# The channel mix in fp32 on two row tiles, in place of high and low fp16 halves

**Profiler page.** How to read it: one execution, slowest core, us unless ns; L and a number is a source line. 1 busy time by engine, 2 the same in 40 slices (tenths; PEclk the granted TensorE clock), 3 DMA queues, 4 the chain that set the end, 5 groups by cost and what they waited for, 6 DMA issues and landing times.

```text
span 768.9 us, 20128 instructions
## 1 busy us (share of the span) xinstructions
PE 684.8 (89%) x6571; PEld 506.4 (66%) x6571; DVE 636.6 (83%) x1159; ACT 503.4 (65%) x962; POOL 573.7 (75%) x420
## 2 busy tenths in 40 slices
PE   1249999999999999989999999999999999999962
PEld 1137776677777776667677776677777776677730
DVE  5625889889999999979999999988988988977761
ACT  2133466777777776767777776776777776666764
POOL 3654778888888888888888888888888888854362
PEclk9998999999999999999999999999999999999985
DMA  3332323343233332343333322334333333231001
GB/s 71 73 84 65 85 56 80 97 99 88 76 99 97 95 84 73 94 103 72 92 97 95 95 78 77 99 99 98 70 96 94 95 89 77 63 99 55 21 20 42
DMA packets 46500, 62.35 MB, mean 81 GB/s; under 512 B 19039, under 2 KB 34871, under 8 KB 46391
## 3 DMA queue, kind: packets, MB, share of 16 engines
q1 hardware_dynamic: 46151, 60.94, 31.5%
q10 hardware_dynamic: 240, 0.05, 0.1%
HBM read 44.62 MB, written 16.35 MB: 79 GB/s over the span
## 4 chain that ended last, share of the span: by engine, by line
PE 37%; POOL 28%; DVE 16%; issue 11%; DMA 2%; SPq 1%; ACT 1%; POOLq 1%; DVEq 0%; ACTq 0%
PE mixp L460 8%; PE inva L473 7%; PE invb L478 7%; POOL st L1070 6%; POOL st L1035 6%; DVE zl L845 4%; PE misc L574 4%; DVE gmix L856 4%; POOL tcen L1057 3%; POOL tsq L1053 3%; DVE qpix L917 3%; DVE st L937 3%; PE misc L533 2%; POOL zpix L1066 2%; POOL xcen L1047 2%
## 5 line engine op out<-in xcount | busy, mean ns | idle before, releaser
L856 DVE TENSOR_TENSOR gmix<-mixp,freq_w 128x508 f32<-128x508 f32 x256 | 163.6, 681 | 40.5 <-PE mixp L460 38.4
L677 ACT ACTIVATE hid<-misc 128x512 f16<-128x512 f32 x192 | 100.9, 599 | 67.8 <-PE misc L533 67.8
L460 PE MATMUL mixp<-win,zh 60*128 60x254 f16 x1024 | 120.9, 273 | 19.6 <-DVE zl L845 17.1
L473 PE MATMUL inva<-inv,gmix 128*127 128x128 f32 x1024 | 135.9, 276 | 1.2 <-DVE gmix L856 1.2
L478 PE MATMUL invb<-inv,gmix 128*127 128x128 f32 x1024 | 135.2, 275 | 0.0
L473 PEld LDWEIGHTS inva<-inv,gmix 128*127 128x127 f32 x1024 | 129.8, 192 | 4.8 <-issue 3.2
L478 PEld LDWEIGHTS invb<-inv,gmix 128*127 128x127 f32 x1024 | 124.6, 192 | 0.0
L460 PE MATMUL mixp<-win,zl 60*128 60x254 f16 x1024 | 119.6, 269 | 0.0
L1035 POOL TENSOR_TENSOR st<-st,neg_half 128x16 f32<-128x16 f32 x32 | 95.3, 2977 | 28.1 <-DVE st L946 28.1
L686 ACT ACTIVATE hid<-hid 128x512 fp8e5<-128x512 f16 x192 | 106.2, 627 | 0.0
L1070 POOL TENSOR_TENSOR st<-st,neg_half 128x16 f32<-128x16 f32 x32 | 92.8, 2901 | 10.8 <-DVE st L983 10.8
(11 more groups left out here) (104 smaller groups left out, 1219.6 us busy)
## 6 DMA issues: line engine op xcount, KB each, us to landing
xin<-in_x_dram SPq DMA_DIRECT2D x64, 192.0 KB, 3.4
xres<-in_x_dram SPq DMA_DIRECT2D x64, 192.0 KB, 4.1
out_dram<-ob SPq DMA_DIRECT2D x64, 192.0 KB, 3.6
taps<-cz_scratch SPq DMA_DIRECT2D x32, 292.5 KB
crm<-rm_scratch SPq DMA_DIRECT2D x64, 96.0 KB
cz_scratch<-cz SPq DMA_DIRECT2D x64, 48.8 KB
cx<-in_x_dram SPq DMA_DIRECT2D x32, 96.0 KB
rm_scratch<-rm_t SPq DMA_DIRECT2D x128, 4.0 KB
```

Source lines behind the costliest of these rows:

```text
L460: mm = pe.matmul(mixp[q][:, e * HID2:(e + 1) * HID2], zpart[r0:r0 + KC, 2 * s + e, :], win[r0:r0 + KC, wpart, :], start=(e == 0 and zpart ...
L473: mm = pe.matmul(inva[0:HID, q * PX:(q + 1) * PX], gmix[:, s % 2, q, 0:HID], inv[:], start=True, stop=True, skip_group_check=True)
L677: act.activation(hid16[:, 3 * c + g, :], bank[banks[g]][:], ACT.Copy).then_inc(hid16_ready, 1)
L856: dve.tensor_tensor(gmix[:, s % 2, 2 * q:2 * q + 2, 0:HID2], mixp[q][:, 0:2 * HID2].rearrange("p (e c) -> p e c", e=2), freq_w[:], ALU.mul ...
```

**Starting point.**

- time, median of 3 runs: 771.65 us (771.38 to 771.93)
- the profiled execution: 770.88 us, span 768.9 us
- TensorE matmuls (PE) busy: 684.8 us, 89%
- TensorE weight loads (PEld) busy: 506.4 us
- VectorE (DVE) busy: 636.6 us, 83%
- GpSimd (POOL) busy: 573.7 us, 75%
- ScalarE (ACT) busy: 503.4 us, 65%
- 390.00 to 411.75 us, one step: PE 21.11 us, DVE 19.90 us, POOL 18.14 us, ACT 15.68 us, granted clock 1.00

**Task.**

```python
x = x + _L0_conv_ref(_ln_c(x), w_pc, w_in, fft_w, w_out)   # (4, 48, 128, 128), float32
t = _to_tokens(x)
t = t + _L0_ffn_ref(_ln_t(t), W1, b1, W2, b2)
...
def _L0_conv_ref(x, w_pc, w_in, fft_w, w_out):
    x1 = _conv(x[:, :dc], w_pc, 'SAME')                     # 3x3 on a quarter of the channels
    x = jnp.concatenate([x1, x[:, dc:]], axis=1)
    x = _conv(x, w_in, 'VALID')                             # the mix: 48 -> 254 channels
    xp = x.reshape(B, C, H // P, P, W // P, P).transpose(0, 1, 2, 4, 3, 5)
    xf = jnp.fft.rfft2(xp) * fft_w                          # 8x8 patches
    xp = jnp.fft.irfft2(xf, s=(P, P))
    x = xp.transpose(0, 1, 2, 4, 3, 5).reshape(B, C, H, W)
    a, b = jnp.split(x, 2, axis=1)
    x = jax.nn.gelu(a, approximate=False) * b
    return _conv(x, w_out, 'VALID')
```

**Patch.** The coefficients are copied from PSUM by ScalarE as fp32 into one tile `zc`, with a semaphore `coef_ready` that stands where `lo_ready` stood. `low_parts` and its two calls of each step are gone. The mix makes one fp32 matmul for each `e` and `q`, where it made four fp16 ones, and the weights `win` are fp32, written twice from the transposed input.

```diff
-        win32 = sb("win32", [KC, HID2])
-        win = sb("win", [128, 2, HID2], F16)
+        win = sb("win", [128, HID2])
...
-        zh = sb("zh", [128, PAIRS, 128], F16)
-        zl = sb("zl", [128, PAIRS, 128], F16)
+        zc = sb("zc", [128, PAIRS, 128])
...
                 if s == 0:
-                    pe.wait_ge(lo_ready, upto(2 * n + 2))
+                    pe.wait_ge(coef_ready, upto(2 * n + 2))
                 pe.wait_ge(gmix_ready, upto(8 * n + 2 * s))
                 for e in range(2):
-                    for zpart, wpart in ((zh, 0), (zl, 0), (zh, 1), (zl, 1)):
-                        for q in range(2):
-                            r0 = HALF * q
-                            mm = pe.matmul(mixp[q][:, e * HID2:(e + 1) * HID2],
-                                           zpart[r0:r0 + KC, 2 * s + e, :], win[r0:r0 + KC, wpart, :],
-                                           start=(e == 0 and zpart is zh and wpart == 0),
-                                           stop=(zpart is zl and wpart == 1), skip_group_check=True)
-                            if e == 1 and zpart is zl and wpart == 1:
-                                mm.then_inc(mix_done, 1)
+                    for q in range(2):
+                        y0 = HALF * q
+                        mm = pe.matmul(mixp[q][:, e * HID2:(e + 1) * HID2], zc[y0:y0 + KC, 2 * s + e, :],
+                                       win[y0:y0 + KC, :], start=(e == 0), stop=True, skip_group_check=True)
+                        if e == 1:
+                            mm.then_inc(mix_done, 1)
...
-                        act.activation(zh[0:KSPAN, 4 * q:4 * q + 4, :].rearrange("p i c -> p (i c)"),
-                                       bank[(3, 0)[q]][0:KSPAN, :], ACT.Copy).then_inc(hi_ready, 1)
+                        act.activation(zc[0:KSPAN, 4 * q:4 * q + 4, :].rearrange("p i c -> p (i c)"),
+                                       bank[(3, 0)[q]][0:KSPAN, :], ACT.Copy).then_inc(coef_ready, 1)
...
-            def low_parts(t, q):
-
-                n = at(t, 3)
-                dve.wait_ge(hi_ready, upto(2 * n + q + 1))
-                dve.tensor_tensor(zl[0:KSPAN, 4 * q:4 * q + 4, :].rearrange("p i c -> p (i c)"),
-                                  bank[(3, 0)[q]][0:KSPAN, :],
-                                  zh[0:KSPAN, 4 * q:4 * q + 4, :].rearrange("p i c -> p (i c)"),
-                                  ALU.subtract).then_inc(lo_ready, 1)
...
-                if live(t, 3):
-                    low_parts(t, 0)
...
-                if live(t, 3):
-                    low_parts(t, 1)
```

More of the change, by code:

```diff
@@ L189, in metaformer_kernel @@
         conv_read = sem("conv_read")
-        hi_ready = sem("hi_ready")
+        coef_ready = sem("coef_ready")
         gelu_ready = sem("gelu_ready")
@@ L209, in metaformer_kernel @@
         mr_ready = sem("mr_ready")
-        lo_ready = sem("lo_ready")
         gmix_ready = sem("gmix_ready")
@@ L544, in step @@
                     pe.wait_ge(conv_read, upto(before(2)))
-                    pe.wait_ge(lo_ready, upto(2 * before(3)))
+                    pe.wait_ge(coef_ready, upto(2 * before(3)))
                     pe.wait_ge(tpix_ready, upto(2 * before(4)))
@@ L598, in step @@
                 if live(t, 4):
-                    pe.wait_ge(lo_ready, upto(2 * n + 1, 2 * STEPS))
+                    pe.wait_ge(coef_ready, upto(2 * n + 1, 2 * STEPS))
                     project(t, 0, bank[3])
@@ L603, in step @@
                     pe.wait_ge(qpix_ready, upto(k + 1))
-                    pe.wait_ge(lo_ready, upto(2 * n + 2, 2 * STEPS))
+                    pe.wait_ge(coef_ready, upto(2 * n + 2, 2 * STEPS))
                     if peeled:
@@ L809, in setup @@
                 dve.tensor_copy(wt32[:], inva[0:40, HID2:2 * HID2]).then_inc(wT_out, 1)
-                dve.tensor_scalar(win32[:], inva[0:KC, 0:HID2], SCALE, None, ALU.mult).then_inc(set_dve, 1)
+                for base in (0, HALF):
+                    dve.tensor_scalar(win[base:base + KC, :], inva[0:KC, 0:HID2], SCALE, None, ALU.mult)\
+                       .then_inc(set_dve, 1)
                 dve.tensor_scalar(pc32[:], raw_pc[:], SCALE, None, ALU.mult).then_inc(set_dve, 1)
@@ L825, in setup @@
                 dve.tensor_copy(b8[:], raw_b[:], saturate=False).then_inc(set_dve, 1)
-                dve.wait_ge(set_dve, 12 + 14)
+                dve.wait_ge(set_dve, 12 + 15)
                 dve.tensor_copy(bq[:], b8[:]).then_inc(set_dve, 1)
@@ L830, in setup @@
                 dve.tensor_copy(eye8[:], eye[:], saturate=False).then_inc(set_dve, 1)
-                for base in (0, HALF):
-                    dve.tensor_copy(win[base:base + KC, 0, :], win32[:]).then_inc(set_dve, 1)
                 dve.tensor_copy(wpc[:, :, 0:CC], pc32[:]).then_inc(set_dve, 1)
+                dve.wait_ge(set_dve, 12 + 19)
+                dve.tensor_tensor(wpc[:, :, CC:2 * CC], pc32[:], wpc[:, :, 0:CC], ALU.subtract).then_inc(set_dve, 1)
                 dve.wait_ge(set_dve, 12 + 20)
[L835 to L839, removed]
-            def low_parts(t, q):
-                n = at(t, 3)
-                dve.wait_ge(hi_ready, upto(2 * n + q + 1))
-                dve.tensor_tensor(zl[0:KSPAN, 4 * q:4 * q + 4, :].rearrange("p i c -> p (i c)"),
-                                  bank[(3, 0)[q]][0:KSPAN, :],
-                                  zh[0:KSPAN, 4 * q:4 * q + 4, :].rearrange("p i c -> p (i c)"),
-                                  ALU.subtract).then_inc(lo_ready, 1)
+                dve.sem_inc(set_done, 1)
             def weigh(t, s):
```

**Estimate beforehand.** TensorE was taken to set the pace, busy 21.11 of 21.75 us a step. With 4.5 to 7 us from 32 steps and about 1 us from setup and emptying, 771.65 - 5.8 - 1 = 764.9; predicted 765 us, range 758 to 771.

**Outcome.** The edit cost 0.86% of the run time.

The changed kernel takes 776.85 us (775.30 to 778.37, 5 runs), the kernel before 771.38 us (767.17 to 771.93, 5 runs): the ratio is 1.0086, 95% interval 1.0065 to 1.0107. (The ratios here are estimated over all runs of both kernels; the two medians alone give 1.0071.) The change makes the kernel slower by 0.9%.

A forecast was written before the change was run, and what follows sets the result against it.

The forecast's parts named there:

- The four mixes of a step cost TensorE about the same: TensorE's mixes: 0.88 us each in fp16, 0.85 us in fp32 if both row tiles still run together.
- 0.14 to 0.22 us a step come back: VectorE's weigh, begun at 401.28, can begin at 401.06 to 401.14; statistics and residual follow; 4.5 to 7 us over 32 steps.
- The rest becomes a wait at the second mix: Of TensorE's 0.56 us wait per step before the first mix, what is not won back moves to the second mix.
- About 1 us more from the setup and the emptying: Outside the steps, the pipeline's setup and emptying were to give about 1 us more gain.
- The strongest way to slower: fp32 matmuls or weight loads don't overlap across row tiles: mix 1.7 us, about 870 us in all; chance of slower 0.14.
- 0.76 for faster: The chance given to a faster kernel, beside 0.10 for within 0.2% and 0.14 for slower.
- The step it reckoned with, 21.75 us: The length taken for one of the 32 steps, with TensorE busy for 21.11 us of it.

**Why the prediction was wrong.**

In a step TensorE does four mixes. Behind each of the first two comes a projection, and behind the second projection the hidden product, the first matmuls of the feed-forward part. VectorE weighs the mixed coefficients by frequency and later adds the input to the projection (the residual), for which the hidden product waits. Between the two it does a reduction and three small operations of 16 elements a partition.

The main cause of the slowdown is the fp32 mix itself. With it alone, VectorE's subtractions and their wait kept, the kernel took 777.77 us against 770.81 us (ratio 1.0091, 1.0070 to 1.0112), as much as the whole loss of the change (1.0086). With the subtractions alone taken away it took 768.78 us (ratio 0.9967), a gain of the pipeline's filling alone. A step of the changed kernel is 0.24 us longer (21.72 against 21.48): the fp32 mix alone made it 0.15 us longer, the missing subtractions alone 0.09.

- **"The four mixes of a step cost TensorE about the same."** This is the step that failed. The sum had the right rate (the line it cited shows the two records of an fp32 product, but not their 0.11 us, which the distances in the trace bear out): fp32 pairs on two row tiles do run together, one pair of records every 0.21 us, 0.85 us a mix. It left out the start of a mix. The weight load of an fp32 record takes 187 ns where the fp16 one took 94, and the first pair of each mix lasts 478 ns where the others last 374 (that the load stretches the pair is read from the records; no run changed it alone). A mix takes 0.97 and 1.06 us to the next work where it took 0.89 and 0.97. Only the third and fourth mix lie in the part of a step where TensorE waits for nobody, and they make up about 0.16 us. With the fp32 mix alone the step grew by 0.15 us, and the 26 steps outside the fill and the turn of the loop by 4.5 us together (5.7 us in the changed kernel). The Trainium skill, "TensorE: Matmul & The Clock Gate", section "Weight-path perf modes", says that fast weight load works for inputs other than fp32; the trace agrees, 94 against 187 ns for the same 60 by 128 weights.
- **"0.14 to 0.22 us a step come back" from the subtractions.** Wrong: without them, and with the fp16 mix kept, a step grew by 0.09 us. The prediction followed VectorE from the weigh to the residual and took the small operations in between at their length before. The first of them, 0.44 us long for 16 elements, was not work but a wait: it ended with GpSimd's addition of the output (403.78 and 403.75 us). That addition did not start earlier, since it comes behind the bias addition to y and GpSimd's own queue. So when VectorE came 0.23 us sooner, a little more than forecast, the operation grew to 0.67 us, and the residual did not come earlier; another 0.08 us went before its start. The 0.64 us that TensorE saved at the first mix went into the two longer mixes behind it (0.16), a wait at the second mix (0.2) and one ahead of the hidden product (0.36). Doing the residual ahead of these small operations removed the latter (the hidden product then came 1.01 us behind the second projection, not 1.51) and shortened the step from 21.72 to 21.18 us; the kernel took 765.17 us. That shows where the gain was held. That it was GpSimd's hold on VectorE rests on the common ends: in the kernels before and after, 26 of 32 such operations began under the addition and all 26 ended with it, while those that met no addition took 0.16 to 0.17 us. GpSimd's addition was not taken away by itself. The Trainium skill, "SBUF — State Buffer", section "Who interferes with whom", says that a VectorE instruction with two SBUF inputs contends with a GpSimd instruction that reads SBUF, that a VectorE reduction never does, and that the ports they share are an exclusive lock; the trace agrees, since the operation with two inputs ended with the addition, while the reduction with one (0.94 us) ran beside it at its usual length.
- **"The rest becomes a wait at the second mix."** Half right: the second mix starts 0.2 us late (0.74 us behind the start of the work ahead of it, where it was 0.55), and more stands ahead of the hidden product, 1.51 us behind the second projection where it was 1.15.
- **"About 1 us more from the setup and the emptying."** The size was about right and on the good side: the fourth step's transform starts 1.5 us earlier after, and 2.8 us earlier with the subtractions alone removed; but nothing of it was won at the end.
- **The turn of the loop** was in no term. With the fp32 mix TensorE stands still for 3.4 to 3.5 us there (in three kernels), with the fp16 mix for 1.7, 1.8 and 2.2 us. It cost 1.8 us with the fp32 mix alone and 3.2 us in the changed kernel, whose profile also shows the lower clock for 3.4 us right behind the gap. The first packet that carries the next TensorE instructions starts about 1 us ahead of the end of TensorE's last product with the fp32 mix, and 2.9 to 3.7 us ahead of it with the fp16 mix. The kernels with the fp32 mix also have 2048 fewer TensorE instructions, so it may be the length of the program and not fp32 that moves the packets. Neither that, nor that the packets set the gap, was tried; it stays open.
- **The strongest way to slower** was row tiles that don't overlap in fp32, at 870 us. They overlap. The loss came mainly from two small costs, 0.08 to 0.09 us at each mix and once 2 to 3 us, that the prediction did not weigh at all, and its 0.76 for faster was far too sure for a forecast gain of 7 us in 772. The step it reckoned with, 21.75 us, was the width of a window; a step measured 21.48 us.

**What to carry to other kernels.**

When matmuls go from fp16 to fp32 on small tiles, count the rate and then the first weight load of every group, above all of groups in a stretch where TensorE has no other wait: 0.08 to 0.09 us at each of two mixes, and a longer stop where the loop goes round, outweighed the removal of two 0.68 us subtractions from an engine that was not the bottleneck. When an engine's time is freed, look for a tiny operation with an odd length between there and the next handover: if it ends together with a GpSimd operation in step after step, it is probably a wait and will swallow what arrives earlier. Here, doing the residual ahead of the small operation turned the change from 0.9% slower into 0.8% faster than the kernel before (765.17 against 770.81 us), while the same move alone brought nothing (770.38 us).

**What the runs showed of the hardware that was not expected.**

- A VectorE operation on 16 elements a partition took 0.17, 0.44 or 0.67 us, by how much of GpSimd's 2.12 us addition was still to run. The residual (one input in PSUM, one in SBUF), moved ahead of it, began under that addition and took its usual 0.68 us. VectorE's scaling by 1/48 of as many elements (line 904 after) took 0.69 us where it had taken 0.16 before: it moved under the 1.44 us multiplication of GpSimd, and ended with it (403.32 and 403.29).
- At the one turn of the loop TensorE idled 3.4 to 3.5 us in the three kernels with the fp32 mix and 1.7 to 2.2 us in the three with fp16. In two of the former the granted clock then stood at about 1.2 GHz for 3.4 us, in the third, after 3.50 us of idleness, it stayed at 2.4 GHz. The two steps of the turn took 4.9 and 5.2 us more than two ordinary steps with the lower clock, and 3.6 us more without it.
- In the six kernels TensorE went on 1.8 to 2.7 us behind the end of the second of two 16 KB instruction packets around the turn. With fp32 the two started 0.2 us apart, with fp16 1.9 to 2.7 us apart.
